# The experts' output biases: from the output's transpose into the sum of the down products

### What is the reference?

```python
def _L0_ffn_ref(x, gate_w, gate_b, w1, b1, w2, b2, gamma, beta):
    gate_logits = x @ gate_w + gate_b
    topk_vals, topk_idx = jax.lax.top_k(gate_logits, K)      # K = 2 of E = 16
    topk_w = jax.nn.softmax(topk_vals, axis=-1)
    h = jax.nn.relu(jnp.einsum('bsh,ehf->bsef', x, w1) + b1)  # H = 64, F = 128
    expert_out = jnp.einsum('bsef,efh->bseh', h, w2) + b2
    sel = jnp.take_along_axis(expert_out, topk_idx[:, :, :, None], axis=2)
    moe = jnp.sum(topk_w[..., None] * sel, axis=2)
    y = x + moe
...
```

### Which lines change?

The product of gates and biases leaves `output` and becomes the last matmul of the second `down` of a tile, with `b2bd` as the weights (64 columns) and `gT` moving (128 columns), into partitions 0 to 63 of the same PSUM sum. The wait for `gT` goes with it, and the first partitions' sum is closed by the new matmul. `output` is left with one matmul.

```diff
                         last = mm(yb[a * C:(a + 1) * C, 0:128], w2[:, e * C:(e + 1) * C], hid[:, a, n, :],
-                                  start=(h == 0 and n == 0), stop=(h == 1 and n == 3))
+                                  start=(h == 0 and n == 0), stop=(h == 1 and n == 3 and a == 1))
+                if h == 1:
+                    j, t = g // TILES, g % TILES
+                    if t == 0:
+                        pe.wait_ge(cb_emptied, i * (2 * CB_USES) + (j + 1) * CB_USES)
+                    last = mm(yb[0:C, 0:128], b2bd[:, t * C:(t + 1) * C], gT[j][:, :], start=False, stop=True)
                 last.then_inc(h_used, 1)
 
             def output(i, g):
 
-                j, t = g // TILES, g % TILES
-
                 pe.wait_ge(yT_taken, i * S2 + g + 1)
-                if t == 0:
-                    pe.wait_ge(cb_emptied, i * (2 * CB_USES) + (j + 1) * CB_USES)
-                mm(yb[:, 128:128 + C], gT[j][:, :], b2bd[:, t * C:(t + 1) * C], start=True, stop=False)
-                mm(yb[:, 128:128 + C], yT[:, :], id2[:, :], start=False, stop=True).then_inc(y_filled, 1)
+                mm(yb[:, 128:128 + C], yT[:, :], id2[:, :], start=True, stop=True).then_inc(y_filled, 1)
```

### What does the profiler show before the change?

The page is one execution under the profiler, slowest core; times in us unless marked ns, Lnnn a source line. Parts: engine busy times, 40 slices in busy tenths (PEclk is TensorE's granted clock), DMA queues, the critical chain, the costliest instruction groups (busy, mean ns, idle before and its releaser), DMA issues.

```text
span 3489.5 us, 90046 instructions
## 1 busy us (share of the span) xinstructions
PE 3103.2 (89%) x36896; PEld 2676.2 (77%) x36896; DVE 2794.5 (80%) x4768; ACT 2122.0 (61%) x4401; POOL 2345.8 (67%) x2052
## 2 busy tenths in 40 slices
PE   2475999999999999999999999999999999999987
PEld 1354788888788888878788888878788787877776
DVE  1148889897988889798988889898898979889963
ACT  1233666666666666667666666767666666766554
POOL 0177777777676777767776777767677776767700
PEclk9988999999999999999999999999999999999999
DMA  4795866849395675939576593948668493853300
GB/s 137 232 313 163 255 221 195 254 143 314 115 283 177 207 238 166 296 108 297 167 233 211 182 281 120 319 133 257 203 192 253 142 307 121 279 158 94 97 5 7
DMA packets 681990, 686.98 MB, mean 197 GB/s; under 512 B 76156, under 2 KB 599408, under 8 KB 665072
## 3 DMA queue, kind: packets, MB, share of 16 engines
q1 hardware_dynamic: 583280, 412.66, 38.3%
q0 software_dynamic: 98304, 268.57, 24.4%
HBM read 406.34 MB, written 274.73 MB: 195 GB/s over the span
## 4 chain that ended last, share of the span: by engine, by line
PE 52%; DVE 20%; ACT 11%; DMA 6%; issue 4%; POOL 4%; SPq 4%; DVEq 0%; POOLq 0%; ACTq 0%
PE hb L599 10%; PE yb L614 9%; PE st L455 7%; ACT hid L910 6%; DMA img<-x_dram 5%; PE hb L473 5%; PE xa L391 5%; DVE wbuf L1038 4%; POOL gath L368 4%; DVE kv_sb L1038 3%; PE xa L413 2%; PE xt L391 2%; PE cb L391 2%; PE cb L536 2%; PE cb L550 2%
## 5 line engine op out<-in xcount | busy, mean ns | idle before, releaser
L368 POOL DMA_INDIRECT gath<-corner_map,idx x2048 | 2345.5, 1145 | 967.9 <-issue 618.5
L1038 DVE TENSOR_TENSOR wbuf<-gath,w 128x1024 f32<-128x1024 f32 x512 | 615.6, 1223 | 153.7 <-PE st L455 87.8
L910 ACT ACTIVATE hid<-hb 128x1024 f32<-128x1024 f32 x512 | 524.8, 1025 | 245.5 <-PE hb L599 242.9
L614 PE MATMUL yb<-hid,w 128*64 128x128 f32 x8192 | 566.8, 279 | 69.8 <-ACT hid L910 51.5
L599 PE MATMUL hb<-xgT,w 64*128 64x128 f32 x8192 | 591.4, 284 | 15.5 <-ACT kv_sb L708 13.3
L599 PEld LDWEIGHTS hb<-xgT,w 64*128 64x128 f32 x8192 | 507.7, 188 | 111.2 <-issue 108.0
L614 PEld LDWEIGHTS yb<-hid,w 128*64 128x64 f32 x8192 | 443.5, 137 | 154.8 <-ACT hid L910 115.7
L391 PE MATMUL xa<-id_sb,img 128*128 128x128 f32 x2048 | 346.2, 295 | 125.0 <-DVE outb L1382 58.8
L455 PE MATMUL st<-id_sb,wbuf 128*128 128x128 f32 x3328 | 430.6, 281 | 23.1 <-DVE wbuf L1038 23.1
L708 ACT ACTIVATE rows<-xa 128x512 f32<-128x512 f32 x512 | 306.8, 599 | 204.2 <-PE xa L391 203.1
L455 PEld LDWEIGHTS st<-id_sb,wbuf 128*128 128x128 f32 x3328 | 369.2, 143 | 52.0 <-issue 26.9
(11 more groups left out here) (192 smaller groups left out, 4081.1 us busy)
## 6 DMA issues: line engine op xcount, KB each, us to landing
corner_map<-rows SPq DMA_DIRECT2D x224, 1024.0 KB
img<-x_dram SPq DMA_DIRECT2D x128, 1024.0 KB
gath<-corner_map,idx POOLq DMA_INDIRECT x2048
corner_map<-rows SPq DMA_DIRECT2D x32, 960.0 KB
out_dram<-outb SPq DMA_DIRECT2D x32, 256.0 KB
interp_sb<-interp_dram SPq DMA_DIRECT2D x1, 1024.0 KB
w<-w_dram SPq DMA_DIRECT2D x1, 512.0 KB
w<-w_dram SPq DMA_DIRECT2D x2, 252.0 KB
```

What stands on the lines that cost most here:

```text
L368: pool.indirect_dma_start(gath[s][:, p, :], None, corner_maps[par].rearrange("y x c -> (y x) c"), bass.IndirectOffsetOnAxis(idx[par][:, g, ...
L614: last = mm(yb[a * C:(a + 1) * C, 0:128], w2[:, e * C:(e + 1) * C], hid[:, a, n, :], start=(h == 0 and n == 0), stop=(h == 1 and n == 3))
L910: nc.scalar.activation(hid[:, :, :, :].rearrange("p a n f -> p (a n f)"), hb[:, :], ACT.Relu).then_inc(h_relu, 1)
L1038: return V.tensor_tensor(out_, a, b, op)
```

### What were the times without the change?

| what | before |
|---|---|
| median of three runs | 3498.13 us (3495.01 to 3501.16) |
| profiled execution, its time / its span | 3491.26 us / 3489.5 us |
| PE busy | 3103.2 us (89%) |
| PE weight loads busy | 2676.2 us (77%) |
| DVE / ACT / POOL busy | 2794.5 (80%) / 2122.0 (61%) / 2345.8 (67%) us |

### What did the forecast say?

The prediction took TensorE to bound the kernel where the change acts. Saving 0.22 us and adding 0.17 us nets 0.05 us per tile, 13 us over 256 tiles, 9 us at 70%: 3489 us, range 3474 to 3504.

### Faster or slower?

The edit cost 0.72% of the run time.

The changed kernel takes 3521.57 us (median of five runs, 3516.95 to 3530.97) against 3498.13 us: a ratio of 1.0072, 95% interval 1.0052 to 1.0093. It is slower by about 23 us (0.7%), outside the range of 3474 to 3504 us and on the other side from the forecast.

The account below looks back on a forecast made before the run.

Parts of the forecast that it names:

- a TensorE nanosecond there counts almost in full: In a mid-kernel stretch of two tiles, nearly every chain piece is a matmul, so TensorE time saved there shortens the kernel.
- one share, 70%: Over the 256 tiles, some wait for DVE or a transfer and give nothing; about 70% of 13 us counts: 9 us.
- The gain of 0.22 us: In the output, the remaining matmul inherits the first's place at 0.36 us, so removing one saves 0.22 us per tile.
- The addition: At the down sum's end, two more instructions, partly beside the other half's last matmul, cost an estimated 0.17 us per tile.
- a gain of 0.05 us: On TensorE per tile, the net claimed: 0.22 us saved less 0.17 us added.
- the latency: The down sum's later end delays the transposed sum's copy by 0.2 us, claimed free since PE hardly waits for it.
- The wait for the transposed gates: It moves with the product into the down sum; claimed harmless, as the gates are copied long before.
- The strongest way to the other side: Lone down-sum matmul doesn't overlap, exposes a weight load: 0.30 against 0.22 us, 3515 us; slower by over 0.2% had 0.14.

### Why was the prediction wrong?

**The main cause: the work moved out of time that TensorE had to wait through anyhow into time that it had not.** The old product stood between the up product and the product of the sampled points, which must wait until ScalarE's ReLU has read the up product's banks. When the old product left, that wait grew from 27.4 to 45.3 us, 17.9 of the 19.6 us of idle time that TensorE gained, while its busy time rose by only 6. At the end of the second down product it fills no such wait: put there into a kernel without any biases' product, it cost 40 us (3481.21 to 3521.57 us) of its 54, and TensorE's idle time fell by only 10 us (415.9 to 405.9). Moved by itself to the other side of the down product's own wait for its ReLU, with the same busy time (3108.7 against 3109.2 us), the same new product makes the kernel 3478.65 us, 0.9962 of the time before; where the change put it, 1.0072. Of the 37.6 us of idle time between these two, 34.4 are the down product's wait for the ReLU. At the end of the first down product, where it fills a wait for a copy, it makes 3488.54 us.

**The step that failed: "a TensorE nanosecond there counts almost in full", with one share, 70%, for what is taken away and what is added.** The chain of waits showed almost only matmuls, and the step took a matmul on the chain for time that would go with it. But a chain names what came last; it doesn't say how close the next releaser is behind. With the product taken out and nothing put in, 56 us of work (256 tiles at 0.22 us) bought only 14 us by the medians, 21 by the ratio, and the sampled points' product's wait for the ReLU grew to 46.2 us. With the product added and the old one kept, 54 us of work cost only 14 us; added without the old one, 40. So there is no one price for a nanosecond: it depends on the waits that follow. Why the addition costs so much less beside the old product is not settled; the largest share of the idle time that it filled there (17.5 of 25.3 us) was TensorE's wait for the image loads.

**The prices of the two products: the gain right, the addition a little too small.** The gain of 0.22 us was borne out: the output's one matmul inherited the dear place and takes 0.36 us. The addition was put at 0.17 us, as the other half's last matmul was to run beside it; it takes 0.21 us. On TensorE the change is thus a draw (0.01 us a tile less) and not a gain of 0.05 us. This alone would have made a forecast of no change, still 23 us from the result.

**Right: the latency costs little.** The later sum was to cost nothing: the output's wait for the copied sum was 2.1 us before and is 1.4 us after, the down product's wait for the copied output 8.1 and 10.5 us. The wait for the transposed gates shows nowhere.

**The strongest way to the other side named the wrong reason.** It had a lone matmul of 0.30 us with an exposed weight load and a time of 3515 us. That the time came near is luck, as the matmul took 0.21 us; and its 0.08 us over 256 tiles make 3519 us in full and 3512 at 70%, so its sum was loose as well. With this product put back into the old place (its sum overwritten) the kernel takes 3488.96 us, 0.9981 of the time before: the product was not too dear.

**The clock took a part that the forecast had not counted.** TensorE's granted clock over the profiled execution went from 0.981 to 0.978. As an estimate from these numbers, which takes TensorE to be at work whenever the clock is low, the clock withheld 0.019 x 3489.5 = 66 us before and 0.022 x 3515.1 = 77 us after: 11 of the 25.6 us between the spans. With 19.6 us idle, and 5 us less busy time at an equal clock, that is the whole difference. Over all runs the share may be larger: the median clock is 0.980 in 31 runs of the kernel before and 0.975 in the five of the changed one, and within those 31 runs 0.001 of clock goes with 2.8 us. Why the clock fell as far as that is not settled: in the kernel with the product at the end of the first down product the sampled points' product waits for the ReLU as long as in the changed kernel (46.5 us), and its clock was 0.982.

**The rival cause, the delay of the sampled points' transposes, was not it.** The new product stands ahead of them, and DVE waited 105.7 instead of 87.8 us for them. If that cost time, it would show in TensorE's waits for DVE: these were 88.0 us before (the weighed corners, the queries, `os_` and the gates), 91.7 in the changed kernel, 3.7 of the 25.6 us between the spans, and 94.7 in the fast one with the product ahead of the ReLU's wait, where DVE waits only 87.5 us for the transposes. And two kernels with equal TensorE busy time (3146.3 and 3144.8 us), one with the product behind the transposes, one with both products, where DVE waits 87.0 and 109.2 us, take 3509.03 and 3509.78 us.

### What carries over to other kernels?

Before work is moved on the busiest engine, look at the next wait behind the place that it leaves and behind the place where it goes: work ahead of a wait for another engine costs only what exceeds the wait, work that no wait follows can cost most of its length (here 40 of 54 us). A chain of waits that is nearly all one engine is not proof that taking time out there pays. If a product needs nothing of what is being waited for, issue it ahead of the wait: here the same two instructions, a few lines higher in the same function, were worth 1.1%.

### What did the runs show of the hardware that was not expected?

**A kernel that is 88% busy on TensorE still lost clock in short spells behind its waits.** Once in a pair of images TensorE waits for DVE twice within two microseconds, and a spell at half speed often follows. In the kernel before (timeline of TensorE, then busy time by stretch; the number behind the five busy times is the granted clock):

```profile
1909.62 0.39 PE L626 MATMUL yb<-id,yT 128*128 128x64 f32 x2
1910.86 0.44 PE L391 MATMUL xa<-id_sb,os_ 128*128 128x128 f32 x2 [0.85 <-DVE os_ L1038]
1911.99 1.77 PE L391 MATMUL cb<-id_sb,qs 128*128 128x128 f32 x8 [0.69 <-DVE qs L1038]
```

```profile
1906.00:1912.00 6.00, 4.46 (x45) 3.71 (x43) 5.96 (x10) 3.82 (x6) 4.78 (x5) 1.00 0.31 92
1912.00:1916.00 4.00, 4.00 (x28) 3.67 (x28) 4.00 (x5) 1.91 (x4) 1.70 (x2) 0.57 0.26 69
1916.00:1920.00 4.00, 4.00 (x41) 3.46 (x40) 2.09 (x6) 1.02 (x1) 0.00 (x0) 1.00 0.55 140
```

In the changed kernel, without the old product ahead of it, the first of these waits is longer by 0.23 us:

```profile
1928.87 0.44 PE L391 MATMUL xa<-id_sb,os_ 128*128 128x128 f32 x2 [1.08 <-DVE os_ L1038]
1930.00 1.09 PE L391 MATMUL cb<-id_sb,qs 128*128 128x128 f32 x8 [0.69 <-DVE qs L1038]
```

```profile
1931.00:1935.00 4.00, 4.00 (x29) 3.45 (x28) 3.75 (x5) 2.93 (x5) 0.94 (x1) 0.57 0.24 70
```

A granted clock of 0.57 over these 4 us is mostly 1.2 GHz, the lower of the two levels, against 2.4 GHz at 1.00; matmuls take longer in it (eight transposes 1.77 us, 1.04 us in another tile). Counted in slices of 1 us with a granted clock under 0.90, from 362 to 3460 us, there were 13 such spells with 55 us in the kernel before (386 us idle), 16 with 80 us in the changed one (406), 22 with 108 us with the product left out (416) and 7 with 28 us with the old and the new one (361). A spell at half speed costs at most half its length, so the step from 55 to 80 us is worth up to 12.5 us, near the 11 us above. The longer double wait did not make this step: before and after, 8 of the spells follow it. The spells that follow a wait for an image load grew most, from 3 with 15 us to 4 with 33 us, and those behind longer waits for ScalarE from 2 with 8 us to 4 with 16 us. So in these four idle time went with lost clock, and added work with clock regained; that the removal paid less, and the addition cost less, than their durations lies in part there.

The Trainium skill (TensorE: Matmul & The Clock Gate, section "What's actually happening") says that the gate goes by how busy TensorE has recently been. These traces agree: before and after, each of the 29 spells starts beside a wait of 0.69 us or more. But neither the length of a wait nor the sum of idle time tells how many there will be. In the kernel with the product at the end of the first down product the double wait is longer (1.15 and 0.69 us), and there were 10 spells with 40 us, 5 of them behind it; in the fastest kernel, with 368 us idle, there were 15 with 67 us.

**The same product costs 0.21 us behind matmuls of its own shape and 0.36 us behind others.** Behind the down product, which also uses half the array's columns, it took 0.21 us of the chain. Between the full-array transposes and the up product it took 0.36 us, and TensorE's busy time was 37 us above that of the changed kernel (3146.3 against 3109.2). Between full-array transposes and the down product it took 0.36 us as well, but the down product behind it then took 0.87 instead of 1.02 us, and the busy time stayed at 3108.7 us. So the 0.15 us goes with the change of shape and not with the product. The Trainium skill (TensorEngine Tiling (Array Packing), section "Key Properties") says "Changing tiling mode (not just tile) drains the TensorE"; the 0.15 us here agree with it.
